# Second layer's keys and values made inside the first feed-forward of a four-layer transformer kernel

**Profiler page.** How to read it: one execution, slowest core, us unless ns; L and a number is a source line. 1 busy time by engine, 2 the same in 40 slices (tenths; PEclk the granted TensorE clock), 3 DMA queues, 4 the chain that set the end, 5 groups by cost and what they waited for, 6 DMA issues and landing times.

```text
span 1734.8 us, 38775 instructions
## 1 busy us (share of the span) xinstructions
PE 1430.5 (82%) x12639; PEld 1098.2 (63%) x12639; DVE 1141.9 (66%) x3004; ACT 808.8 (47%) x1792; POOL 427.3 (25%) x749
## 2 busy tenths in 40 slices
PE   4889999987999887999875836588838998988977
PEld 2667777765666566778764615566626777766765
DVE  4767777776666666788874536743336878888851
ACT  1645555654433255666661213322206666666633
POOL 2000000001111132333312346723241222222221
PEclk9999999998999988999986968699959999999989
DMA  8999000000000030000001100131110000000000
GB/s 230 269 111 105 0 0 0 0 1 1 1 1 0 0 113 2 7 3 3 6 4 34 40 28 13 40 103 45 47 34 1 2 0 0 0 0 0 0 2 25
DMA packets 109760, 55.07 MB, mean 32 GB/s; under 512 B 44593, under 2 KB 102578, under 8 KB 109474
## 3 DMA queue, kind: packets, MB, share of 16 engines
q1 hardware_dynamic: 106146, 46.53, 14.4%
q0 software_dynamic: 3520, 7.31, 1.3%
HBM read 27.09 MB, written 26.74 MB: 31 GB/s over the span
## 4 chain that ended last, share of the span: by engine, by line
PE 58%; DVE 19%; issue 9%; POOL 5%; ACT 4%; SPq 2%; POOLq 1%; DVEq 1%; DMA 1%; ACTq 0%
PE bank L1586 49%; PE bank L1590 9%; DVE PTs L2334 4%; DVE negm L2320 2%; DVE negm L2323 2%; ACT Pm L1425 1%; DVE VxF L787 1%; SPq L883 1%; POOL token_rows_by_expert L1112 1%; ACT PTs L1382 1%; DVE st L2119 1%; POOLq L657 1%; ACT Qz L1382 1%; DVE rk L2484 1%; POOL yn L1319 1%
## 5 line engine op out<-in xcount | busy, mean ns | idle before, releaser
L1425 ACT ACTIVATE Pm<-bank,negm 128x256 f32<-128x256 f32 x784 | 321.6, 472 | 347.1 <-DVE negm L2323 257.0
L1586 PE MATMUL bank<-kT,Qz 64*128 64x256 f32 (+2 forms) x1568 | 306.1, 410 | 9.7 <-ACT Pm L1425 7.2
L1590 PE MATMUL bank<-ident,Pm 128*128 128x128 f32 x1568 | 235.7, 287 | 61.0 <-DVE PTs L2334 56.0
L2334 DVE TENSOR_TENSOR PTs<-bank,PTs 128x512 f16<-128x512 f32 x384 | 251.4, 683 | 33.1 <-ACT PTs L1382 32.1
L1590 PEld LDWEIGHTS bank<-ident,Pm 128*128 128x128 f32 x1568 | 179.8, 145 | 135.1 <-issue 89.6
L1586 PEld LDWEIGHTS bank<-kT,Qz 64*128 64x128 f32 (+1 forms) x1568 | 187.7, 192 | 84.4 <-issue 49.6
L2323 DVE TENSOR_REDUCE negm<-bank 128x2 f32<-128x512 f32 x264 | 176.5, 687 | 82.0 <-PE bank L1586 78.1
L1382 ACT ACTIVATE PTs<-bank 128x512 f16<-128x512 f32 (+1 forms) x388 | 218.3, 603 | 3.6 <-PE bank L1590 3.5
L1586 PEld LDWEIGHTS bank<-VxF,PTs 128*128 128x128 f16 (+1 forms) x4672 | 186.5, 101 | 11.8 <-DVE PTs L2334 3.0
L1586 PE MATMUL bank<-VxF,PTs 128*128 128x65 f16 (+3 forms) x4672 | 190.7, 190 | 2.0 <-DVE PTs L2334 1.9
L1586 PE MATMUL bank<-Qz,R 128*128 128x128 f16 x978 | 91.9, 230 | 23.4 <-ACT Qz L1382 13.6
(11 more groups left out here) (312 smaller groups left out, 2148.0 us busy)
## 6 DMA issues: line engine op xcount, KB each, us to landing
token_rows_by_expert<-trash SPq DMA_DIRECT2D x10, 1782.0 KB, 18.3
Qz<-token_rows_by_expert SPq DMA_DIRECT2D x62, 66.0 KB, 1.8
Qz<-expert_rows_by_token SPq DMA_DIRECT2D x12, 256.0 KB, 3.1
R<-in_L_ffn_ew SPq DMA_DIRECT2D x2, 1024.0 KB, 7.2
R<-in_L_ffn_w SPq DMA_DIRECT2D x1, 2048.0 KB, 9.5
R<-in_L_xattn_Wkv SPq DMA_DIRECT2D x2, 768.0 KB, 7.1
R<-in_L_ffn_w SPq DMA_DIRECT2D x1, 1408.0 KB, 12.4
R<-in_L_xattn_Wq SPq DMA_DIRECT2D x2, 512.0 KB, 4.1
```

The source lines that it names most:

```text
L1425: last = act.activation(Pm[:, k % 4, qt * S:(qt + 1) * S], bank[k % 2][:, qt * S:(qt + 1) * S], ACT.Exp, bias=negm[:, k % 4, qt:qt + 1])
L1586: return pe.matmul(o, l, r, start=start, stop=stop)
L1590: return pe.transpose(o, i, ident[0:n, 0:n])
L2334: dve.tensor_tensor(PTl[:, k % 4, :], bank[2 + k % 2][:, :], PTh[:, k % 4, :], ALU.subtract).then_inc(s.pt[1].sem, 1)
```

**Timings so far.**

| | us |
|---|---|
| three runs | 1726.42, 1730.5, 1726.02 (median 1726.42) |
| span of the profiled execution | 1734.8 |
| PE busy | 1430.5 (82%) |
| DVE busy | 1141.9 (66%) |
| ACT busy | 808.8 (47%) |
| POOL busy | 427.3 (25%) |

**Reference program.**

```python
# layer 0, feed-forward (per token, float32)
def swiglu(x, w1, w2, w3):
    h = x @ w1
    return h * sigmoid(h) * (x @ w2) @ w3
# all 8 experts weighted by the gate's top two, plus swiglu(x, sw1, sw2, sw3); then x = layernorm(x + y)

# layer 1, attention: keys and values come from the context alone, queries from x
q, k, v = x @ Wq, ctx @ Wk, ctx @ Wv          # 16 heads of 8
p = softmax(q @ k.T * 8 ** -0.5)
x = layernorm(x + (p @ v) @ Wo)
```

**Change tried.** The `early` part of layer 1 moves from behind the fourth chunk of layer 0's feed-forward to behind the first one, on TensorE, VectorE and ScalarE. The column of ones is written by two VectorE operations of 256 elements. `ffn_end` and `boundary` go for this pair of stages: the prologue makes queries 0, 1 and 2, and the fourth chunk's rows and query 3 become steps of the first batch, behind head 4. GpSimd's normalisation of the fourth chunk goes between the first two and the last two of its masks for batch 0. A one-column `memset` stands behind each `partition_all_reduce` of weight maxima. The loads that waited for the meeting wait for the last down-projection.

```diff
@@ att_schedule
     for i in range(A.nh):
         st += [(kind, k) for kind, k in head_steps(i) if k >= 0 or not first]
+        if first and i == 4:
+            st += [("lastrows", 0), ("q", 3)]
@@ att_prologue
-    if A.n == 1:
-        return [("q", j) for j in range(4)]
     return [("q", 0), ("q", 1), ("q", 2)] + ([("sn", 0)] if A.null else [])
@@ chunks
-        def chunks(eng, F, body):
+        def chunks(eng, F, body, behind_first=None, last=NCH):
             body(0, True)
-            with eng.Fori(1, NCH) as c:
+            if behind_first:
+                behind_first()
+            with eng.Fori(1, last) as c:
                 body(c, False)
@@ sync
-            sp.wait_ge(engines_done["pe"], 2)
+            need(sp, ffn_s[0].y, NCH * FFN[0].E)
@@ gpsimd: largest (and behind the reduction of amx)
                 pool.partition_all_reduce(uprowall[:, n:n + 1], uprow[:, n:n + 1], P, RMAX).then_inc(up_max, 1)
+                pool.memset(poolpad[:, :], 0.0)
@@ gpsimd: attention, prologue of layer 1
                         need(pool, s.ring.act, 5)
-                        masks(None, 0)
+                        need(pool, ffn_s[0].y, NCH * FFN[0].E)
+                        masks(None, 0, (0, 4))
+                        last_rows()
+                        masks(None, 0, (8, 12))
                         return
@@ scalar: attention
+                        elif kind == "lastrows":
+                            need(act, ffn_s[0].lnf, NCH + 1)
+                            ffn_ln_evac(FFN[0], move, NCH - 1).then_inc(ffn_s[0].lne.sem, 1)
@@ scalar: feed_forward
-                chunks(act, F, body)
+                chunks(act, F, body, (lambda: early(ATT[1])) if F.n == 0 else None)
@@ tensor: attention
-                    need(pe, f.lne, 0 if A.n - 1 in ROUTED else NCH)
...
-                        need(pe, f.gle, NCH)
-                        if FFN[A.n - 1].k == 1:
-                            need(pe, f.wte, NCH)
+                        need(pe, f.lne, 1)
+                        need(pe, f.gle, 1)
...
                     elif kind == "q":
+                        if A.n == 1:
+                            need(pe, ffn_s[0].lne, NCH + (k == NCH - 1))
+                            need(pe, ffn_s[0].gte, NCH)
+                            need(pe, ffn_s[0].gle, NCH)
...
+                        elif kind == "lastrows":
+                            fills_read(b, m)
+                            turn_rows(FFN[0], NCH - 1)
@@ tensor: feed-forward
+            def early_read(A):
+                need(pe, att_s[A.n].ring.act, (sum(step[0] in FILLS for step in att_early(A)) + 1) // 2)
+                need(pe, att_s[A.n].ring.dve, sum(step[0] in FILLS for step in att_early(A)) // 2)
+
+            def next_context():
+                early(ATT[1])
+                early_read(ATT[1])
...
-                chunks(pe, F, body)
+                chunks(pe, F, body, next_context if F.n == 0 else None)
@@ tensor, scalar, vector, gpsimd: order of the layers
-                if n < 3:
+                if n in ROUTED:
 
                     early(ATT[n + 1])
                     ffn_end(FFN[n])
-                    boundary(pe, "pe", n + 2)
+                    boundary(pe, "pe", n + 1)
@@ vector: values_scale_and_ones
-                elif A.n != 2:
-
-                    for kt in range(2 if A.dh == 64 else 2 * B):
+                elif A.n == 1:
+
+                    high, low = (v[:, 0:2304].rearrange("p (n e) -> p n e", e=9)[:, :, A.dh] for v in (VxH, VxL))
+                    one = vscale[:, A.n:A.n + 1].to_broadcast([P, 256])
+                    link(dve.tensor_copy(high, one))
+                    dve.tensor_tensor(low, one, high, ALU.subtract).then_inc(ones_set, 1)
+                elif A.n == 0:
+
+                    for kt in range(2):
```

More of the change, by code:

```diff
@@ L464, in build @@
         trash = sb("trash", [P, ROW])
+        poolpad = sb("poolpad", [P, 1])
         unused = sb("unused", [P, 135], U32)
@@ L1085, in early, with attention @@
                     first_context(A)
-            def attention(A):
+            def attention(A, last_rows=None):
                 s = att_s[A.n]
@@ L1361, in feed_forward @@
                 if F.n == 0:
-                    chunks(pool, F, body)
+                    chunks(pool, F, body, last=NCH - 1)
                     count[0] = start + 2 * NCH
+                    return lambda: body(NCH - 1, False)
             early(ATT[0])
+            last_rows = None
             for n in range(4):
-                attention(ATT[n])
-                feed_forward(FFN[n])
+                attention(ATT[n], last_rows)
+                last_rows = feed_forward(FFN[n])
                 if n < 3:
                     early(ATT[n + 1])
-                    boundary(pool, "pool", n + 2)
+                    if n > 0:
+                        boundary(pool, "pool", n + 1)
         @block.scalar
@@ L1559, in body @@
                             move(xnT[:, (B - 1) * S:B * S], bank[6][:, 0:S]).then_inc(s.lne.sem, 1)
-                chunks(act, F, body)
+                chunks(act, F, body, (lambda: early(ATT[1])) if F.n == 0 else None)
             def ffn_end(F):
                 s = ffn_s[F.n]
[L1565 to L1570, removed]
+                for c in range(NCH):
+                    need(act, s.lnf, c + 1)
+                    ffn_ln_evac(F, move, c).then_inc(s.lne.sem, 1)
             early(ATT[0])
@@ L1575, in _ @@
                 feed_forward(FFN[n])
-                if n < 3:
+                if n in ROUTED:
                     early(ATT[n + 1])
                     ffn_end(FFN[n])
-                    boundary(act, "act", n + 2)
+                    boundary(act, "act", n + 1)
         @block.tensor
@@ L1893, in ffn_end @@
                 if A.n != 3:
[L1895 to L1902, removed]
+                    early_read(A)
+                for c in range(NCH):
+                    need(pe, ffn_s[F.n].lne, c)
+                    turn_rows(F, c)
+            def early_read(A):
[4 more added lines that the diff above has]
+                early_read(ATT[1])
             def routed_by_token(F):
@@ L2632, in feed_forward, with next_context @@
                 used = []
+                context_links = [0]
+                def next_context():
+                    count[0] = start + used[0]
+                    early(ATT[1])
+                    context_links[0] = count[0] - (start + used[0])
                 def body(c, first):
@@ L2639, in chain @@
                         ins.then_inc(dve_chain, 1)
-                        dve.wait_ge(dve_chain, c * per_links + (start + n[0]))
+                        dve.wait_ge(dve_chain, c * per_links + (start + context_links[0] + n[0]))
                     for kind, k in ffn_schedule(F, first):
@@ L2741, in body @@
                     assert F.n == 3 or n[0] == per_links, (F.n, n[0])
-                chunks(dve, F, body)
-                count[0] = start + used[0] * NCH
+                chunks(dve, F, body, next_context if F.n == 0 else None)
+                count[0] = start + used[0] * NCH + context_links[0]
             early(ATT[0])
@@ L2748, in _ @@
                 feed_forward(FFN[n])
-                if n < 3:
+                if n in ROUTED:
                     early(ATT[n + 1])
-                    if n in ROUTED:
-                        token_tail(FFN[n])
-                    boundary(dve, "dve", n + 2)
+                    token_tail(FFN[n])
+                    boundary(dve, "dve", n + 1)
 def kernel(**inputs):
```

**After the run.** Change in run time: -0.2%.

| | before | after |
|---|---|---|
| median of 20 runs, us | 1729.58 | 1726.1 |
| lowest and highest, us | 1726.02, 1734.74 | 1722.18, 1729.98 |
| ratio (95% interval) | 1 | 0.998 (0.9971 to 0.9989) |
| span of the profiled execution, us | 1734.8 | 1723.6 |

So the change takes about 3.5 us off the time (1.9 to 5.0), 0.2% of it.

A forecast was written before the change was run, and what follows sets the result against it. It took no engine as the limit for long where the change acts, but a serial stretch of 28.9 us behind the fourth chunk; -24.9 + 16 + 4 = -5 us gave 1721.5 us, range 1713 to 1729.

The forecast's parts named there:

- the first scores start about 4 us behind the fourth chunk's last add: End of layer 0's feed-forward: first scores wait only for query 1's copy, 3.9 us behind the add; 24.9 us go.
- stop TensorE for 16 us: Between first and second chunk: keys 5.7 us, ones about 1 and values 9.3 make TensorE wait, all of it lost.
- its way to the other side: Pause behind the first chunk eats 27 us through low-clock restart and queued copies, giving 1732 us; slower had chance 0.14.
- The fourth chunk's rows and query 3: Inside layer 1's first batch: they block TensorE for a copy and a fill, put at 4 us.
- The dummy: Behind GpSimd's reduction: put at nothing, as the 6.15 us GpSimd loses lie ahead of the reduction.
- The sum, -5 us: Whole kernel: -24.9 us removed, +16 pause behind the first chunk, +4 in the first batch.
- faster by over 0.3%: Whole kernel's time: the likeliest outcome at 0.46, against within 0.3% at 0.40 and slower at 0.14.

**Why the prediction was right in direction and wrong in its sum.**

**Main cause.** The one part of the change that gains time is the ones, the column beside the values: two VectorE operations of 256 elements in place of 32 of 16. Put alone into the kernel before, they gave 0.9969 of its time (0.9954 to 0.9984) and shortened the stretch from the first chunk's last add to layer 1's first residual from 207.0 to 202.9 us. With the 32 operations put back into the changed kernel the time was 1.0031 (1.0017 to 1.0045) of before, where the changed kernel had 0.998; so the rest of the change costs time by itself. The move of keys and values behind the first chunk, and the meeting of all engines (`boundary`) that went, gave nothing on top of the ones: with them the stretch is 207.7 us, 0.7 longer than before. The time did fall, as forecast, but the forecast gain was to arise in this stretch, and there it did not; as far as the stretch goes, the right direction is luck.

Point by point:

- *With keys and values already made, the first scores start about 4 us behind the fourth chunk's last add, and 24.9 us go.* Right as a wait: they started 4.5 us behind it, not 28.9. But TensorE had stood idle for 1.9 us, and the first score matmuls ran at the low clock (granted 0.57 from 611 to 615 us), so the first maximum came 23.5 us earlier (30.05 to 6.55; 5.68 in two variants in which these matmuls ran at the full clock).
- *Made behind the first chunk, keys (5.7 us), ones (1) and values (9.3) stop TensorE for 16 us.* This step failed: the pause cost 20.1 us (41.54 to 61.66 from the first chunk's add to the second's). The ones held the values back by 1.8 us (467.22 to 469.00 us), where 1 was put. TensorE went on 0.6 us behind the last copy, and before the change it had gone on 0.1 us ahead of the add. And 2.6 us were the restart at 1.2 GHz, shown by filling the pause with 40 throw-away matmuls: the interval fell to 59.09 us. The prediction named this restart only as its way to the other side and gave it no term.
- *The fourth chunk's rows and query 3, made inside the first batch, cost 4 us.* They cost 3.4 us (19.65 to 23.01 from the first score maximum to VectorE's row of weight maxima): TensorE waits there for ScalarE's copy of the rows and goes on with query 3.
- *The dummy, a one-column `memset` behind GpSimd's reduction, does nothing.* Right: without it the kernel took 0.9973 of before, with it 0.998, and the 5.6 us in front of the reduction are the same (5.67 and 5.57). The Trainium skill, page "GPSIMD Engine Reference", section 2.1 "Instruction dispatch", says that the first call to a freshly loaded GpSimd kernel pays an instruction-memory load of about 6 us with no visible instruction. The trace agrees in size and place: 6.15 us before, 5.57 us after, the latter between a pool-configuration instruction at the reduction's line (644.8 us) and the reduction itself; that a load fills the gap no run here shows.
- *The sum, -5 us.* In the stretch it is +0.7 us: -23.5, +20.1, +3.4, and +0.7 from there to the residual, for which the forecast had no term. The forecast put "faster by over 0.3%" first; the measured 0.2% lies under that. Its 1721.5 us also started from 1726.42, the median of three runs, where twenty gave 1729.58.

What the prediction missed in its reasoning is that it priced the ones inside the move. Of its net 4.9 us, 4.75 were the ones (5.75 less 1), so its own numbers said that moving the keys gives next to nothing. Priced one after the other in the stretch: the ones -4.1 us; dropping the meeting and spreading the queries -2.6 up to the first maximum (26.30 to 23.69), +3.2 in the batch (19.65 to 22.83) and +1.0 from there to the residual; the move behind the first chunk +3.25 (204.43 to 207.68). The order matters: with everything else already changed, the ones shorten the stretch by 1.7 us only (209.35 to 207.68). The move takes a pause away from the end of the feed-forward and puts it where TensorE sets the time: kept behind the fourth chunk, the pause was 17.0 us long and cost 17.1; behind the first it was 17.4 us long and cost 20.1.

The Trainium skill, page "VectorE: DVE Perf Modes", section "The TRN2 errata — SBUF-src ops pay a fixed extra latency per instruction", says that VectorE operations that read SBUF are slower than specified by a fixed cost for each instruction. The trace fits a fixed part: the operations of 16 elements mostly took 0.20 us (copy) and 0.23 us (subtraction), those of 256 elements 0.8 and 1.3 us, so 16 times the elements cost about 4 to 6 times as much. How this compares with a specified time no run here shows.

**What stays open.** The timed gain of the changed kernel, 3.5 us (1.9 to 5.0), is not in its stretch (+0.7 us by the first profile of before, +0.4 by the second). So the timed runs show that the ones gain, and the stretch shows only part of the way by which they do. The changed kernel's profile gains 4.5 us ahead of the stretch, in the last batch of layer 0's attention, where no code changed. The granted clock there, of before and then of the kernel with the ones alone:

```profile
400.00:410.00 10.00, 8.67 (x86) 6.75 (x82) 6.60 (x14) 4.76 (x13) 0.00 (x0) 0.76 0.01 2
410.00:420.00 10.00, 7.26 (x73) 6.24 (x74) 4.87 (x10) 1.70 (x4) 0.00 (x0) 0.75 0.01 2
```

```profile
400.00:410.00 10.00, 7.28 (x111) 6.02 (x109) 7.10 (x15) 6.27 (x14) 0.00 (x0) 1.00 0.01 2
410.00:420.00 10.00, 6.91 (x66) 5.25 (x65) 4.90 (x12) 0.19 (x2) 0.00 (x0) 1.00 0.01 2
```

Up to that point the two kernels run the same program. The first chunk's last add stood at 466.1 and 466.6 us in the two profiles of before, at 464.3 us in the changed kernel with the 32 operations put back, and at 460.7 to 462.7 us in the six profiles of kernels with two operations; one of these, with 30 idle VectorE fills that bring the number of instructions back to the old one, had it at 461.8 us. Why the clock falls otherwise there, and whether it does so in the timed runs, was not found. Median less stretch, the rest of the kernel takes 1522.6 us before, 1518.4 changed, 1521.5 with the ones alone, 1523.9 with the idle fills and 1525.4 with the 32 operations put back: a scatter as large as the effects, so the timed ratios can't rank kernels whose stretches differ by 3 us.

**What to carry to other kernels.**

Price each part of a combined change by itself: here the smallest one, 32 tiny operations on a waiting path made into two, gave the gain, and the large restructuring gave nothing on top. Work taken out of a serial stretch and put between two chunks of a loop that TensorE bounds cost its whole waiting time again here, plus a restart at the low clock; whether spreading it through a chunk, so that TensorE never stops, would avoid this was not tried. For effects of a few microseconds compare the stretch between two fixed operations, which repeated within 0.3 us here, and not spans, which did not repeat within 5. But the stretch tells only what happens in it: here it grew by 0.7 us while the timed runs fell by 3.5.

**What the runs showed of the hardware.**

- 256 elements written at a stride of nine took 0.81 to 0.83 us for the copy and 1.28 to 1.29 us for the subtraction, longer than the 0.68 us of a VectorE copy of 512 float32 elements out of a PSUM bank in the trace of the changed kernel. A merged operation is not free.
- Behind the pause, with TensorE at work for 9.5 of 17 us, the granted clock was 0.58 for the first 7 us, and the same 12 matmuls took 4.70 us in place of 2.76. With 40 throw-away matmuls in the pause it was 1.00.
- The GpSimd reduction of 0.38 us has 5.6 to 6.2 us in front of it in which nothing runs, and VectorE stood idle for 8.4 us until its result (9.0 and 8.5 us in the two profiles of before). At 78 us, the same reduction ran 0.1 us behind its input, without such a gap (VectorE's row ended at 78.0 us).
